# Feed-forward stages of a macaron block: the down projection ahead of the hidden and input transposes on TensorE

### What does this kernel compute?

```python
def fp4_quant_dequant(x):          # blocks of 16 along the last dim
    xb = x.reshape(shape[:-1] + (shape[-1] // BLOCK, BLOCK))
    scale = jnp.max(jnp.abs(xb), axis=-1, keepdims=True) / 6.0
    scale = jnp.maximum(scale, jnp.float32(1e-12))
    xn = xb / scale
    idx = jnp.searchsorted(_MID, jnp.abs(xn))
    return (_GRID[idx] * jnp.sign(xn) * scale).reshape(shape)
def fp4_linear(x, w):
    return jnp.einsum('bsk,nk->bsn', fp4_quant_dequant(x), fp4_quant_dequant(w))
...
gate = fp4_linear(x, w_gate)       # 128 -> 352
y = fp4_linear(x, w_up)            # 128 -> 352
h = jax.nn.silu(gate) * y
return fp4_linear(h, w_down)       # 352 -> 128
...
x = x + 0.5 * _L1_ffn_ref(_layernorm(x, axis=-1), ...)   # twice, with an attention between
```

### What was edited?

TensorE's order within a unit becomes: gate and up, down projection of unit u-3, transposes of the next batch's input (in the second unit of a batch), transposes of the hidden values of unit u-2. The order on the other engines and all waits stay as they are.

```diff
                     if u < JF:
                         gate_up(T, u, first)
+                    if active(u - 3, JF, first, last):
+                        down(T, u - 3)
+                    if follows and t == UPB - 1:
+                        transpose_x(T, n, T.at(JF, u + 1))
                     if active(u - 2, JF, first, last):
                         transpose_h(T, u - 2)
-                    if follows and t == UPB - 1:
-                        transpose_x(T, n, T.at(JF, u + 1))
-                    if active(u - 3, JF, first, last):
-                        down(T, u - 3)
```

### What does the profiler show before the change?

The page is one execution under the profiler, slowest core; times in us unless marked ns, Lnnn a source line. Parts: engine busy times, 40 slices in busy tenths (PEclk is TensorE's granted clock), DMA queues, the critical chain, the costliest instruction groups (busy, mean ns, idle before and its releaser), DMA issues. The chain is left out here.

```text
span 1455.4 us, 21598 instructions
## 1 busy us (share of the span) xinstructions
PE 1275.4 (88%) x5818; PEld 782.3 (54%) x5818; DVE 931.2 (64%) x2718; ACT 723.3 (50%) x1817; POOL 296.8 (20%) x343
## 2 busy tenths in 40 slices
PE   4999999799999999999999699999966768876665
PEld 3666665354545454555554366666545555654454
DVE  4566675566666656666665366666578855668884
ACT  3444444366666766666667344444444423344442
POOL 1000001112121212121111100000155541115663
PEclk8999999899999999999999899999968879997877
DMA  8222221000000000000000022322100000000002
GB/s 230 74 81 81 76 82 39 1 1 1 1 1 1 1 2 1 0 1 0 1 1 1 19 84 74 88 80 79 46 0 1 0 0 1 0 1 0 1 0 58
DMA packets 32403, 44.08 MB, mean 30 GB/s; under 512 B 3944, under 2 KB 14384, under 8 KB 32304
## 3 DMA queue, kind: packets, MB, share of 16 engines
q1 hardware_dynamic: 32304, 42.97, 9.8%
HBM read 40.60 MB, written 2.36 MB: 30 GB/s over the span
## 5 line engine op out<-in xcount | busy, mean ns | idle before, releaser
L1033 DVE CUSTOM_DVE_ANT_0 bank<-bank,mask_kq 128x512 f32<-128x512 f32 (+3 forms) x512 | 238.4, 517 | 190.3 <-PE bank L908 190.3
L1135 ACT ACTIVATE arena<-bank,nmax 128x512 f32<-128x512 f32 (+3 forms) x512 | 264.0, 524 | 158.1 <-DVE nmax L1033 153.7
L684 ACT ACTIVATE hbuf<-tbuf 128x512 f32<-128x512 f32 x256 | 161.2, 632 | 249.5 <-DVE tbuf L582 246.0
L582 DVE SCALAR_TENSOR_TENSOR tbuf<-bank,wb 128x512 f32<-128x512 f32 x256 | 175.1, 690 | 158.6 <-PE bank L788 143.4
L795 PE MATMUL bank<-hbuf,downT 128*128 128x512 f32 x512 | 263.0, 597 | 11.1 <-ACT hbuf L684 11.1
L786 PE MATMUL bank<-yT_hi,upT_hi 128*128 128x512 f32 x256 | 184.2, 720 | 0.7 <-DVEq L358 0.7
L908 PE MATMUL bank<-q,k 64*128 64x512 f32 (+3 forms) x1024 | 174.6, 460 | 2.1 <-ACT arena L1135 1.2
L1192 POOL TENSOR_TENSOR vscaled<-arena,rinv 128x512 f32<-128x512 f32 x64 | 66.7, 1042 | 447.0 <-DVE rinv L1038 447.0
L917 PE MATMUL bank<-arena,vscaled 128*64 128x512 f32 (+3 forms) x1024 | 152.0, 439 | 0.0
L908 PEld LDWEIGHTS bank<-q,k 64*128 64x128 f32 x1024 | 89.0, 188 | 85.6 <-issue 37.7
L425 POOL TENSOR_SCALAR rstd_pow<-mv 128x4 f32<-128x4 f32 x48 | 16.2, 337 | 546.5 <-DVE mv L392 544.6
(11 more groups left out here) (174 smaller groups left out, 2124.5 us busy)
## 6 DMA issues: line engine op xcount, KB each, us to landing
wb<-w_scratch SPq DMA_DIRECT2D x128, 256.0 KB, 3.1
out_dram<-x_res SPq DMA_DIRECT2D x1, 2048.0 KB, 8.7
arena<-in_L_attn_W_qkv_dram SPq DMA_DIRECT2D x3, 512.0 KB, 8.5
arena<-in_L_ffn_w_down_dram SPq DMA_DIRECT2D x1, 1024.0 KB, 7.2
arena<-in_L_attn_W_o_dram SPq DMA_DIRECT2D x1, 512.0 KB, 6.8
x_res<-in_L_attn_x_dram SPq DMA_DIRECT2D x1, 256.0 KB, 2.8
w_scratch<-wT SPq DMA_DIRECT2D x16, 16.0 KB, 1.4
arena<-in_L_ffn_w_down_dram SPq DMA_DIRECT2D x1, 176.0 KB, 3.1
```

The costliest lines, as they stand in the source:

```text
L582: nc.vector.scalar_tensor_tensor(tbuf[g % 3][:, :], bank[g % 3][:, :], 0.0, wb[g // CPE % WBR][:, :], ALU.max, ALU.mult).then_inc(s["t"], 1)
L684: nc.scalar.activation(hbuf[g % 3][:, :], tbuf[g % 3][:, :], ACT.Square).then_inc(s["h"], 1)
L1033: nc.vector.tensor_tensor_reduce(bank[c % 4][:, 0:w], bank[c % 4][:, 0:w], mask_kq[:, 0:w], -1.0, FAR, ALU.add, ALU.min, nmax[g % 2][:, m: ...
L1135: nc.scalar.activation(prob[g % 2][:, h, ROWS[kt]:ROWS[kt + 1]], bank[c % 4][:, 0:S - kt * P], ACT.Exp, scale=-1.0, bias=nmax[g % 2][:, m: ...
```

### How long did it take before?

| | |
|---|---|
| time, median of 3 runs | 1456.81 us (1455.49 to 1458.88) |
| the profiled execution | 1457.16 us, span 1455.4 us |
| mean granted clock of TensorE | 0.938 of full speed |
| busy share of the span | TensorE 88%, VectorE 64%, ScalarE 50%, GpSimd 20% |

### What happened to the run time?

The kernel now needs 2.2% more time.

The changed kernel takes 1489.5 us (median of 4 runs, 1489.26 to 1490.95), the kernel before 1457.85 us: 1.0221 times the time before, 95% interval 1.0204 to 1.0239, so 31.7 us slower. Its profiled execution took 1489.26 us, with a span of 1487.5 us.

A forecast was written before the change was run, and what follows sets the result against it. It took TensorE in the feed-forward stages to wait on inputs GpSimd finishes late. Joins of 12 x 3.4 + 2 x 1.3, less about 2 us, gave 41 us, taken down to 38: 1495 us, between 1478 and 1508.

The forecast's parts named there:

- free 1.72 us a batch: Feed-forward, behind the input's transposes: moving the down projection alone lets gate products start at 1155.96 instead of 1157.68.
- ScalarE's unchanged order: Feed-forward joins: hidden copy 0.81, normalisation 1.65, input copy 0.60 follow the input's transposes; 5.75 us against 3.46, 2.3 lost.
- begin at the lower clock: Gate products after some 3.2 us of TensorE idling: 1.0 to 1.7 us more until the up product is done.
- Its price of a whole join: Feed-forward join where a batch is normalised: 3.4 us lost; about 1.3 us where nothing is normalised.
- the count of the joins: Seven joins in each of two feed-forward stages, one of the seven without normalisation: 12 x 3.4 + 2 x 1.3.
- The sum: Both feed-forward stages: 12 x 3.4 + 2 x 1.3, less about 2 us at the ends: 41 us lost.
- the two ends of the stages: There the down projection no longer queues behind the last transposes: about 2 us off the loss.
- the 3 us that the prediction took off its sum: Whole kernel: loss taken down from 41 us to 38, since part of the clock may come back.
- The strongest way to the other side: Feed-forward joins: copies and normalisation hidden after all, 14 x 1.72 us gained, 1433 us; faster 0.05.

### Why was the prediction right, and where its sizes were off?

The main cause of the 31.7 us: ScalarE's order was left as it was. TensorE now does the hidden transposes behind the input's, and ScalarE still copies the hidden values, normalises a later batch and only then copies the input on which the next batch's gate products wait. With only the input's copy moved ahead on ScalarE, and TensorE's changed order kept, the kernel took 1450.9 us instead of 1489.5. About half of the loss is that wait itself. The other half is TensorE's clock. In these joins TensorE comes to the input's transposes at the lower clock whatever the order (1.11 us for the four). Before the change the down projection ran behind them, and the four gate products then took 1.75 us; now nothing but the wait stands there, and they take 2.71 us. With the transposes swapped but the down projection left behind them, they took 1.45 us, and the kernel 1474.0 us.

What each order makes of one join in the first feed-forward stage, in us, from the timelines (the join goes from the input's transposes to the end of the up product; the last column is a batch from gate products to gate products). In the fifth row gate and up vary from join to join: 4.98 to 5.06 in seven of ten, 4.27 to 4.30 in three.

| order | transposes to gate | gate and up | join | batch |
|---|---|---|---|---|
| before | 3.46 | 2.94 | 6.40 | 17.09 |
| transposes swapped alone | 5.38 | 2.64 | 8.02 | 18.80 |
| down projection moved alone | 1.79 | 4.49 | 6.28 | 16.89 |
| both (the change) | 5.30 | 4.45 | 9.75 | 20.39 |
| both, normalisation first on ScalarE | 3.85 | 5.06 | 8.91 | 19.54 |
| both, input's copy first on ScalarE | 2.18 | 4.15 | 6.33 | 16.99 |

Point by point:

- The prediction said that the down projection, once out of the way, would free 1.72 us a batch. Moved alone it let the gate products start 1.67 us sooner. It gained little, though: 1453.0 us for the whole kernel, 4.8 us under the time before, since gate and up, begun at the lower clock, took 1.55 us longer.
- It said that ScalarE's unchanged order would turn this into a loss: the gate products would start 5.75 us after the input's transposes instead of 3.46. They start after 5.30. The term was 0.45 us too large: the ten transposes took 2.39 us, not 2.5, and ScalarE's steps overlap by some 0.1 us each (a copy of 0.81 us that starts at 1168.31 is followed by the next step at 1169.01).
- It said that the gate products would probably begin at the lower clock, for 1.0 to 1.7 us more. Gate and up took 4.45 us instead of 2.94, 1.51 more, with a granted clock of 0.54 in the join. The Trainium skill, TensorE: Matmul & The Clock Gate, section "HAM oscillation — how this bites in real kernels", describes a loop in which a wait between groups of matmuls brings the clock down each time, so that every group starts at the lower level. The trace agrees: the four gate products of this batch took 2.71 us, and the same four a unit later, behind a busy TensorE, 1.35.
- Its price of a whole join was 3.4 us: 2.3 for the later start and 1.1, near the low end of 1.0 to 1.7, for the clock. Over the ten joins of this kind the start came 1.92 us later and gate and up took 1.61 us longer, 3.53 together. That 3.4 fits so well is in part luck: one term was too large and the other too small.
- The step that failed is the count of the joins. The sum took seven in each stage, twelve at 3.4 us and two without a normalisation at 1.3. But at the first of the seven no hidden values are transposed yet, as their transposes run two units behind gate and up, so the change reorders nothing there. In the first stage it looked like this, before and then after:

```profile
1067.10 1.12 PE L1407 MATMUL bank<-ident,arena 128*128 128x128 f32 x4 [3.41 <-POOL arena L283]
1068.90 2.71 PE L1417 MATMUL bank<-fgT,f_xT 128*128 128x352 f32 x4 [0.69 <-ACT f_xT L1350]
```

```profile
1065.28 1.12 PE L1407 MATMUL bank<-ident,arena 128*128 128x128 f32 x4 [5.20 <-POOL arena L283]
1067.08 2.71 PE L1417 MATMUL bank<-fgT,f_xT 128*128 128x352 f32 x4 [0.69 <-ACT f_xT L1350]
```

In both the gate products start 1.80 us after the input's transposes. This join and its like in the second stage cost 0.33 and 0.00 us where the sum had 3.4 each. The ten others cost 3.13 to 3.37 us in the first stage and 3.43 to 4.33 in the second, 35.3 us together. The two without a normalisation cost 0.71 and 0.73 us instead of 1.3; there gate and up took 0.82 and 0.86 us longer.

- A smaller step failed too: 2 us were to be gained at the two ends of the stages, where the down projection would no longer queue behind the last transposes. From the end of a stage's last up product to the end of its last down projection it took 25.17 us instead of 24.93 in the first stage and 19.10 instead of 19.76 in the second, a gain of 0.4 us. There the down projection now waits for VectorE's addition of the unit before, and the transposes stand behind it; the longest such wait, in the first stage:

```profile
1209.72 2.90 PE L1439 MATMUL bank<-fdT,arena 128*128 128x128 f32 x12 [3.37 <-DVE x_res L1263]
```

No run isolates this.

- The two feed-forward stages together lost 36.8 us, under the 41 of the sum, while the span grew by 32.1. The other 4.7 us, won back where the code is unchanged, no step foresaw; the 3 us that the prediction took off its sum were meant for the clock in the joins. 1.8 us of it came ahead of the first feed-forward stage and 2.9 us in the attention stage between the two, which took 97.50 us at a granted clock of 0.98 instead of 100.37 at 0.95. In the four other orders the first feed-forward stage began at 1050.64 to 1054.26 us (1052.12 before, 1050.29 after the change), so the 1.8 us are no more than these starts differ anyway. The attention stage took 98.6 to 99.1 us there; what makes its clock differ stays open.

The strongest way to the other side, the copies and the normalisation hidden and 14 x 1.72 us gained (1433 us), did not come even where they were put out of the way: with the input's copy first on ScalarE the kernel took 1450.9 us, for the gate products, though they started 1.28 us sooner than before the change, still began at the lower clock, and gate and up took 1.21 us longer. Nor were there 14 joins in which the copy and the normalisation could be hidden: only ten have both.

### What carries over to other kernels?

When work is reordered on one engine, read the order in which the engine that drains its results works: a step that used to fill a wait there can come to stand in front of the step that everything waits for. The consumer's order has to move with the producer's; here one such move turned a loss of 31.7 us into a gain of 6.9. Moving TensorE work out of the way of the next matmuls into an earlier wait frees less than its duration if the clock came back during that work: here the gate products started 1.67 us sooner, and gate and up took 1.55 us longer. And before a cost is multiplied by a count of passes, the first and the last pass of a pipelined loop have to be looked at one by one, since work of earlier units is not there yet or no longer there.

### What did the runs show of the hardware that was not expected?

The two parts of the change don't add: the transposes swapped alone cost 16.3 us, the down projection moved ahead alone gained 4.8 us, and together they cost 31.7, some 20 us more than the sum. With only the transposes swapped, the down projection, run in 2.32 us inside the wait on ScalarE, was free in time: the gate products started 5.38 us after the input's transposes, and 5.30 without it. And behind it they took 1.45 us, without it 2.71.

Getting TensorE to its products sooner can also make them slower. With ScalarE's normalisation put first in the changed kernel, they started 1.57 us sooner on average over ten joins, and gate and up took 4.81 us instead of 4.55. With the input's copy put first, so that TensorE had no wait between the transposes and the products, they started 2.19 us after the transposes began, and gate and up took 4.16 us, less than 4.55.
